# Diagonal blocks of a transposed adjacency matrix by TensorE transpose instead of by load, with a new call order

### Which function is being tuned?

```python
A_norm = relu((A + A.T) * 0.5)                 # the change acts here
D = sum(A_norm, axis=1);  d = where(D > 0, D ** -0.5, 0)
L_norm = eye(N) - d[:, None] * A_norm * d[None, :]
x = x + relu(L_norm @ (layernorm(x) @ W))
# Mamba2: in-projection, convolution of 4 taps, softplus(dt), chunks of 128 with
# decays exp(segsum), state scan, skip, gate, RMS norm, W_out, then W_lin + b_lin
x = x + mamba2(layernorm(x))
```

### What does the change do?

The block on the diagonal of the transposed matrix is no longer loaded; TensorE transposes the block of `adj` into a PSUM bank of its own and VectorE adds it from there, as an addition of its own behind that of the rest of the piece. The mirrors have three banks instead of four. The largest piece of `adj_t` is now 7 blocks (896 columns) instead of 8, and there are six buffers of it instead of five. The early weights (193 KB) are loaded behind all others; their product comes later, on the bank of the diagonals, and waits for all additions. The lists of calls of GpSimd, ScalarE, VectorE and TensorE are reordered throughout; of these only the beginning of TensorE's list is shown.

```diff
-WC_IN_AT, SMALL_AT = 5, 25
+SMALL_AT = 25
+PIECES_T = [(_j, max(_a, _j + 1), _b) for _j, _a, _b in PIECES]
+PIECE_MAX = max(b - a for _, a, b in PIECES_T) * P
-RING = 5
+RING = 6
-        p_mir = bank[LQ:]
+        p_mir, p_diag = bank[LQ:7], bank[7]
...
-                sp.dma_start(S_[:, j, cols], adj[take].rearrange("(p c) -> p c", p=P)).then_inc(piece_in[n], 16)
+                landed = diag_in[j] if a == j else piece_in[n]
+                sp.dma_start(S_[:, j, cols], adj[take].rearrange("(p c) -> p c", p=P)).then_inc(landed, 16)
                 wait(sp, added, n - RING + 1)
-                sp.dma_start(at[n % RING][:, 0:(b - a) * P], adj_t[take].rearrange("(p c) -> p c", p=P)).then_inc(piece_in[n], 16)
-                if n == WC_IN_AT:
-                    sp.dma_start(w_early, early).then_inc(wc_in, 16)
+                _, a, b = PIECES_T[n]
+                take = slice(PIECE_T_AT[n], PIECE_T_AT[n + 1])
+                if a < b:
+                    sp.dma_start(at[n % RING][:, 0:(b - a) * P], adj_t[take].rearrange("(p c) -> p c", p=P)).then_inc(piece_in[n], 16)
                 if n == SMALL_AT:
                     sp.dma_start(w_late[:, :], late).then_inc(w_landed, 16)
+                    sp.dma_start(w_early, early).then_inc(wc_in, 16)
...
             def add(n):
                 j, a, b = PIECES[n]
-                dve.wait_ge(piece_in[n], 32)
-                cols = S_[:, j, a * P:b * P]
-                v_.tensor_tensor(cols, cols, at[n % RING][:, 0:(b - a) * P], ALU.add).then_inc(added, 1)
+                _, first, b = PIECES_T[n]
+                cols = S_[:, j, first * P:b * P]
+                if a == j:
+                    if first < b:
+                        dve.wait_ge(diag_in[j], 16)
+                        dve.wait_ge(piece_in[n], 16)
+                        v_.tensor_tensor(cols, cols, at[n % RING][:, 0:(b - first) * P], ALU.add)
+                    dve.wait_ge(diag_mm, j + 1)
+                    blk = S_[:, j, j * P:(j + 1) * P]
+                    v_.tensor_tensor(blk, blk, p_diag[:, 0:P], ALU.add).then_inc(added, 1)
+                else:
+                    dve.wait_ge(piece_in[n], 32)
+                    v_.tensor_tensor(cols, cols, at[n % RING][:, 0:(b - a) * P], ALU.add).then_inc(added, 1)
...
             def mirror(m):
-                if m == WC_SLOT:
-                    pe.wait_ge(wc_done, 1)
-                wait(pe, mir_done, m - 3)
+                wait(pe, mir_done, m - 2)
...
+            def diagonal_t(j):
+                pe.wait_ge(diag_in[j], 16)
+                wait(pe, added, pieces_to(j - 1) + 1 if j else 0)
+                t_.transpose(p_diag[:, 0:P], S_[:, j, j * P:(j + 1) * P], ident[:, :]).then_inc(diag_mm, 1)
...
             def out_weights():
-                wait(pe, mir_done, WC_SLOT - 3)
+                pe.wait_ge(added, len(PIECES))
...
+            diagonal_t(0)
+            diagonal_t(1)
+            product(0, 2)
+            mirror(0)
+            product(0, 3)
+            mirror(1)
+            diagonal_t(2)
             product(0, 1)
-            mirror(0)
-            product(0, 2)
-            mirror(1)
+            mirror(2)
+            product(0, 0)
+            diagonal_t(3)
+            product(1, 2)
+            product(1, 3)
             product(1, 1)
-            product(0, 0)
-            mirror(2)
-            product(1, 0)
-            out_weights()
-            product(1, 2)
-            product(0, 3)
```

More of the change, by code:

```diff
@@ L55, with places @@
     PIECES += [(_j, _a, _b) for _a, _b in zip(_cut, _cut[1:])]
[L56 to L59, removed]
+PIECES_T = [(_j, max(_a, _j + 1), _b) for _j, _a, _b in PIECES]
+PIECE_MAX = max(b - a for _, a, b in PIECES_T) * P
+def places(pieces):
+    at = [0]
+    for _, a, b in pieces:
+        at.append(at[-1] + (b - a) * P * P)
+    return at
+PIECE_AT, PIECE_T_AT = places(PIECES), places(PIECES_T)
 EARLY = {"W_out_t": DI, "W_lin": F, "norm_w": 2}
@@ L237, in gnn_mamba @@
         aexp_done, aneg_done = sem("aexp_done"), sem("aneg_done")
+        diag_in, diag_mm = [sem(f"diag_in{j}") for j in range(KT)], sem("diag_mm")
         wc_mm, wc_done = sem("wc_mm"), sem("wc_done")
@@ L1024, in _ @@
             add(3)
+            stats(0)
             degree(0)
             normed_x(0)
+            add(4)
+            stats(1)
             diagonal(0)
-            stats(1)
-            add(4)
             add(5)
+            add(6)
             degree(1)
-            normed_x(1)
             diagonal(1)
-            add(6)
             stats(2)
             add(7)
+            normed_x(1)
             stats(3)
@@ L1039, in _ @@
             add(8)
+            normed_x(2)
             diagonal(2)
-            out_weights()
-            normed_x(2)
             add(9)
             stats(4)
+            stats(5)
+            stats(6)
             degree(3)
@@ L1051, in _ @@
             degree(4)
-            stats(6)
+            add(12)
             diagonal(4)
             normed_x(4)
-            add(12)
             add(13)
             degree(5)
+            normed_x(5)
+            diagonal(5)
             add(14)
@@ L1060, in _ @@
             stats(7)
-            normed_x(5)
-            diagonal(5)
+            add(16)
             degree(6)
+            diagonal(6)
+            add(17)
+            normed_x(6)
+            degree(7)
             stats(8)
[L1065 to L1069, removed]
+            diagonal(7)
+            normed_x(7)
             add(18)
-            normed_x(7)
-            diagonal(7)
             stats(9)
@@ L1075, in _ @@
             degree(8)
-            diagonal(8)
             stats(11)
             stats(12)
+            diagonal(8)
             add(19)
+            normed_x(8)
             stats(13)
-            normed_x(8)
+            stats(14)
             degree(9)
             add(20)
-            stats(14)
             diagonal(9)
+            normed_x(9)
+            add(21)
+            degree(10)
             stats(15)
-            normed_x(9)
-            degree(10)
-            add(21)
+            add(22)
             diagonal(10)
             normed_x(10)
-            add(22)
+            add(23)
             degree(11)
+            add(24)
             diagonal(11)
-            add(23)
+            degree(12)
             normed_x(11)
-            add(24)
-            degree(12)
-            add(25)
             diagonal(12)
@@ L1103, in _ @@
             diagonal(13)
+            add(25)
             degree(14)
+            diagonal(14)
             normed_x(13)
-            diagonal(14)
+            degree(15)
             normed_x(14)
-            degree(15)
             diagonal(15)
@@ L1174, in _ @@
             aggr2(2)
+            conv_tap(1, 0, 0)
+            decayed_g(0, 2)
             conv_tap(1, 2, 2)
+            shift2(2)
+            operands(0, 2)
+            conv_tap(1, 2, 1)
+            conv_tap(1, 1, 2)
             next_state(0, 1)
[L1177 to L1181, removed]
             operands(0, 3)
+            conv_tap(1, 2, 0)
             skip(0, 1)
-            decayed_g(0, 2)
+            decayed_g(0, 3)
             conv_tap(1, 1, 1)
-            decayed_g(0, 3)
-            conv_tap(1, 2, 0)
             steps_in(2)
@@ L1203, in _ @@
             link(2, 10)
-            decayed_g(1, 0)
[L1205 to L1208, removed]
-            operands(1, 0)
-            cum_part(2, 3)
-            decayed_g(1, 1)
+            conv_tap(2, 0, 2)
+            cum_part(2, 0)
+            operands(1, 0)
+            operands(1, 1)
+            cum_part(2, 1)
+            cum_part(2, 2)
+            cum_part(2, 3)
+            decayed_g(1, 0)
             next_state(0, 3)
@@ L1215, in _ @@
             residual(3)
-            operands(1, 1)
             stats2(3)
+            decayed_g(1, 1)
+            skip(1, 0)
             aggr2(3)
-            skip(1, 0)
             next_state(1, 0)
+            conv_tap(2, 0, 0)
             mean_square(0)
-            conv_tap(2, 0, 0)
-            decayed_g(1, 2)
+            conv_tap(2, 2, 2)
             shift2(3)
             operands(1, 2)
+            decayed_g(1, 2)
+            next_state(1, 1)
             skip(1, 1)
-            next_state(1, 1)
-            conv_tap(2, 2, 2)
             conv_tap(2, 1, 2)
+            conv_tap(2, 1, 1)
             conv_tap(2, 2, 1)
-            conv_tap(2, 1, 1)
+            conv_tap(2, 1, 0)
             conv_tap(2, 2, 0)
-            conv_tap(2, 1, 0)
+            skip(1, 2)
             operands(1, 3)
+            steps_in(3)
             next_state(1, 2)
-            skip(1, 2)
-            steps_in(3)
             decayed_g(1, 3)
@@ L1262, in _ @@
             cum_part(3, 1)
+            decayed_g(2, 2)
             cum_part(3, 2)
-            decayed_g(2, 2)
+            operands(2, 2)
             cum_part(3, 3)
-            conv_tap(3, 2, 2)
             mean_square(1)
             conv_tap(3, 0, 1)
+            conv_tap(3, 2, 2)
```

(164 more changed lines are left out.)

155 lines of the change are left out of this document (77 added, 78 removed).

### What does the profiler show before the change?

How to read it: one execution, slowest core, us unless ns; L and a number is a source line. 1 busy time by engine, 2 the same in 40 slices (tenths; PEclk the granted TensorE clock), 3 DMA queues, 4 the chain that set the end, 5 groups by cost and what they waited for, 6 DMA issues and landing times.

```text
span 185.2 us, 3403 instructions; the slowest of 8 cores (183.3 to 185.2 us)
## 1 busy us (share of the span) xinstructions
PE 159.1 (86%) x1000; PEld 99.5 (54%) x1000; DVE 131.8 (71%) x431; ACT 119.8 (65%) x312; POOL 80.7 (44%) x116
## 2 busy tenths in 40 slices
PE   0006289998999999999999999898999999999993
PEld 0002035563655565444454576565677867587883
DVE  1534376737858687241985499999999999979772
ACT  2140625396885697114679979999799789885520
POOL 7902113203542467232005054416695368559932
PEclk9999958999999999999999999999999999999997
DMA  5999999999999820000003000040002110031011
GB/s 94 263 299 340 329 320 332 340 317 300 334 292 323 272 75 4 2 0 0 0 0 85 4 0 2 0 90 0 0 4 49 39 57 2 5 87 57 4 57 57
DMA packets 11473, 22.38 MB, mean 121 GB/s; under 512 B 1216, under 2 KB 4416, under 8 KB 11456
## 3 DMA queue, kind: packets, MB, share of 16 engines
q1 hardware_dynamic: 11456, 22.17, 39.8%
HBM read 19.55 MB, written 1.05 MB: 111 GB/s over the span
## 4 chain that ended last, share of the span: by engine, by line
PE 46%; DVE 16%; DMA 13%; ACT 12%; issue 6%; SPq 3%; POOL 2%; DVEq 0%; POOLq 0%; ACTq 0%
PE bank L1336 14%; DMA work<-in_adj_t 13%; PE bank L1406 7%; ACT graph L523 4%; ACT graph L516 4%; PE bank L1463 3%; PE bank L1473 3%; PE bank L1327 3%; DVE graph L950 2%; DVE graph L801 2%; PE bank L1372 2%; PE bank L1359 2%; PE bank L1503 2%; PE bank L1427 2%; DVE x L1015 1%
## 5 line engine op out<-in xcount | busy, mean ns | idle before, releaser
L1336 PE MATMUL bank<-graph,xd 128*128 128x512 f32 x128 | 65.1, 631 | 19.2 <-DVE graph L823 19.1
L1336 PEld LDWEIGHTS bank<-graph,xd 128*128 128x128 f32 x128 | 23.2, 201 | 39.5 <-issue 32.3
L516 ACT ACTIVATE graph<-graph 128x512 f32<-128x512 f32 (+7 forms) x26 | 19.9, 766 | 26.5 <-DVE graph L801 26.4
L364 POOL TENSOR_TENSOR rsd<-deg,half 128x1 f32<-128x1 f32 x16 | 11.8, 740 | 44.6 <-DVE deg L814 44.5
L801 DVE TENSOR_TENSOR graph<-graph,work 128x512 f32<-128x512 f32 (+7 forms) x26 | 22.7, 885 | 10.9 <-DMA work<-in_adj_t 10.9
L950 DVE SCALAR_TENSOR_TENSOR graph<-graph,w_late 128x512 f32<-128x512 f32 x36 | 27.2, 780 | 0.1
L523 ACT ACTIVATE graph<-bank 128x512 f32<-128x512 f32 (+3 forms) x36 | 18.7, 527 | 4.8 <-PE bank L1327 4.8
L1406 PE MATMUL bank<-xnT,w_late 128*128 128x512 f32 x40 | 21.2, 617 | 0.5 <-ACT work L586 0.5
L1327 PEld LDWEIGHTS bank<-ident,graph 128*128 128x128 f32 x120 | 14.4, 143 | 13.5 <-ACT graph L516 6.8
L604 ACT ACTIVATE graph<-bank,ncum 128x128 f32<-128x128 f32 x64 | 18.4, 379 | 2.5 <-PE bank L1429 2.4
L1327 PE MATMUL bank<-ident,graph 128*128 128x128 f32 x120 | 16.9, 279 | 1.3 <-ACT graph L516 1.3
(11 more groups left out here) (114 smaller groups left out, 317.3 us busy)
## 6 DMA issues: line engine op xcount, KB each, us to landing
graph<-in_adj SPq DMA_DIRECT2D x5, 448.0 KB, 11.5
work<-in_adj_t SPq DMA_DIRECT2D x5, 448.0 KB, 14.6
graph<-in_adj SPq DMA_DIRECT2D x5, 384.0 KB, 12.4
work<-in_adj_t SPq DMA_DIRECT2D x5, 384.0 KB, 11.9
graph<-in_adj SPq DMA_DIRECT2D x5, 320.0 KB, 9.8
work<-in_adj_t SPq DMA_DIRECT2D x5, 320.0 KB, 9.5
graph<-in_adj SPq DMA_DIRECT2D x6, 256.0 KB, 6.2
work<-in_adj_t SPq DMA_DIRECT2D x6, 256.0 KB, 6.2
```

The lines of the kernel that those rows point to most:

```text
L364: g_.tensor_tensor(rsd[:, j:j + 1], deg[:, 2, j:j + 1], half[:, 0:1], ALU.pow).then_inc(rsd_done, 1)
L516: a_.activation(cols, cols, ACT.Relu, accum_out=rsp[:, j, slot:slot + 1]).then_inc(relu_done, 1)
L1336: ins = t_.matmul(p_lap[q][:, :], xd[:, k, :], S_[:, k, q * LT:(q + 1) * LT], start=(k == 0), stop=(k == KT - 1))
```

### How fast was the old version?

| | |
|---|---|
| measured | 187.18 us (186.24 to 187.57) |
| the profiled execution | 186.88 us, span 185.2 us |
| TensorE busy | 159.1 us, 86% |
| VectorE busy | 131.8 us, 71% |
| ScalarE busy | 119.8 us, 65% |
| GpSimd busy | 80.7 us, 44% |
| DMA queue of the loads | 22.17 MB, 39.8% of the span |

### What happened to the run time?

Slower: a run takes 1.2% more time than it did.

The changed kernel takes 189.07 us (median of 4 runs, 188.72 to 189.65) against 186.82 us before on the same chip (186.24 to 187.57): 1.0121 of it, with a 95% interval of 1.0093 to 1.0150. It is slower by 2.25 us. On a second chip, used for the experiments, it took 1.0065 of the kernel before (1.0032 to 1.0097).

What follows compares the result with a forecast made beforehand. The prediction took TensorE, not the load, to bound most of the early stage, and VectorE and TensorE to be full behind 110 us. About +1.4 us, with 1.5 us back, left 187.1 us, within 185.0 to 189.2 us.

Steps and rivals of the forecast that it cites:

- up to 110 us the change costs 1.4 us: From the start to 110 us, the sum of what the change adds and saves: about +1.4 us.
- The largest term: 16 transposes added to TensorE at 0.12 us each, about 14 in the full stretch: 1.7 us more.
- A smaller term: The weight product on TensorE moves from a half-speed stretch (0.61 us) to a full-speed one: about 0.2 us less.
- The 0.3 us for three mirror banks in place of four: Up to 110 us, TensorE may wait for ScalarE now and then with one mirror bank fewer: 0.3 us more.
- the new order gives 1.5 us back: Over the whole kernel, the new order of calls saves 1.5 us; TensorE is idle 4.5 of 36 us behind 150 us.
- a quicker end through earlier rows and no half clock: Rival: TensorE's unbroken run starts 2 us sooner, half clock ends sooner, end idle closes: 184.5 us; faster by over 1% 0.29.
- The second block row was to be complete 0.4 us sooner: In the load, two diagonal blocks (0.13 MB) are removed ahead of the second row: some 0.4 us less.

### Why the prediction of no change was wrong

**The outcome.** The change was forecast to leave the time at 187.1 us, within 1%. It took 189.07 us, inside the stated range of 185.0 to 189.2 us but slower than before by 1.2%; slower by over 1% had been given a chance of 0.27.

**The main cause.** The new order of calls behind the graph product makes that part longer: from the first product with the graph weights to the end it took 110.9 us against 108.1 to 108.3 us on most cores of the kernel before. With that order alone put into the kernel before, the part took 110.9 us and the kernel 1.0181 of its time. With the old order put back into the changed kernel, the part took 109.1 to 110.0 us and the kernel 0.9968 of the time before. Of the 2.7 us, 1.8 us lie between the output products of the ninth and of the sixteenth chunk (28.0 us against 26.2 to 26.3), and they came and went with the order in both kernels. The other 0.9 us lie almost all ahead of the ninth chunk. The old order did not take them out of the changed kernel, where a row product and the weight product (1.3 us together) have moved into this part.

**What in the order costs it.** A collision of two engines takes 1.2 of the 2.7 us. VectorE's step for dt took 1.24 us in place of 0.17 and its product with A 0.65 in place of 0.17, each ending within 0.04 us of a GpSimd operation that ran beside it, and TensorE waited 1.21 us for them. With GpSimd's addition held back until both were done, and no call moved, the steps took 0.17 and 0.18 us and the part 109.7 us. Moving TensorE's waiting call behind 1.65 us of other work gained nothing, as the next call that needed VectorE then waited 1.36 us. The other 1.5 us are spread over the new order (0.4 us between the second and third product with the graph weights, 0.4 us more ahead of the ninth chunk, about 0.5 us between the ninth and the sixteenth, 0.1 us at either end) and were not taken apart. The traces point at more such collisions: in this part the same 275 VectorE operations keep VectorE busy for 85.87 us in the kernel before and for 90.38 us with the new order alone. Summed by kind of operation (means of the cores), the increases are 1.3 us on the gating products, 1.2 us on the convolution taps of 512 columns, 1.1 us on the dt steps, 0.7 us on a subtraction behind the running sums (a cast beside it became 1.2 us shorter) and 0.5 us each on the products with A and the steps ahead of dt. All of these but the cast have two inputs in SBUF, while no kind that reads PSUM changed by over 0.05 us. That these longer operations cause the other 1.5 us is not shown.

**What makes the slowest core slower still.** Behind that wait, on two or three of eight cores, the granted clock fell from 2.4 to 1.2 GHz for 3.4 us. On one such core TensorE was busy 1.80 of 3 us in the window before and was then granted 0.79 and 0.64 in the next two. On these cores the ninth to sixteenth chunk took 28.6 to 28.9 us against 28.0, and the whole part 111.7 to 112.8 us against 110.9; the rest of that difference lies behind the sixteenth chunk, where cores without this stretch differ by up to 1 us too. The time is that of the slowest core, so this counts: the median core of the profiled executions went from 184.7 to 185.3 us, the slowest from 185.2 to 187.1. On the second chip, 15 of the 80 core times (ten executions of eight cores) of the changed kernel have a mean granted clock of 0.977 to 0.982, and their median is 187.8 us against 186.7 for the rest. With the old order behind the graph product, and with GpSimd held back, none of 80 has a clock under 0.986. Of the kernel with the wait moved, the profiled execution shows no such stretch, but 14 of 72 core times have 0.977 to 0.979; what brings the fall about is therefore open.

**Step: up to 110 us the change costs 1.4 us.** This had the wrong sign. The third product with the graph weights starts at 107.5 us against 109.5 us (medians of the cores), with the same work ahead of it but for the transposes. The largest term was 1.7 us for 16 transposes on a TensorE that is busy 97 to 99%. One such transpose does take 0.11 us until the next call starts, about what the forecast used, but with the transposes taken out and the diagonal loaded again the first part took 75.2 us, not less than with them (74.9 us on the same chip). The mistake was to read a busy share near 100% as a queue that any new call lengthens. The first two transposes ran while TensorE still waited for its first row; why the others do not show was not settled. A smaller term was misread: the weight product was said to take 0.61 us at half speed and to become 0.2 us shorter. It took 0.61 us at full clock in both kernels. Core 0 of the kernel before, TensorE around that product (busy us, clock, DMA share, GB/s), and the product in the changed kernel, core 1:

```profile
29.30:30.20 0.90, 0.90 (x6) 1.00 1.02 337
```

```profile
76.84 0.61 PE L1375 MATMUL bank<-xnT 128*128 128x128 f32 x4
```

The 0.3 us for three mirror banks in place of four was not measured by itself.

**What shortened the first part.** Up to the first product with the graph weights it went from 76.1 to 73.6 us. With the new early order, the late weights and three mirror banks but the diagonal loaded, it was 75.2 us against 77.3 us with the old ones on the same chip, so these give nearly all of it. Over half of that is moved work: before, 43 of the 64 row products and the weight product stood ahead of that product, after, 42 and none; from its start to the next call's a row product takes 0.86 us and the weight product 0.45 us. This work was not paid again behind it, because it fell into a wait: the ninth chunk's output products begin 74.1 us behind the first product with the graph weights both in the changed kernel and in the kernel before with the new late order, which lacks this work there. In that kernel TensorE waits for the norm:

```profile
78.50 5.32 PE L1338 MATMUL bank<-graph,xd 128*128 128x512 f32 x12
84.82 0.66 PE L1368 MATMUL bank<-ident,xn 128*128 128x128 f32 x4 [1.01 <-ACT xn L545]
```

**Step: the new order gives 1.5 us back.** This was called a guess, and it is the step that decided: behind the graph product the new order takes 2.7 us instead. The row it stood beside, VectorE busy 38.27 of 40 us and TensorE 38.35, says something else: in such a stretch there is no slack to take in a shift of 0.4 us between two engines, so a reordering can lose as well as gain.

**Step: a quicker end through earlier rows and no half clock.** The second block row was to be complete 0.4 us sooner. Its diagonal was corrected at 23.8 us against 22.8 (medians of the cores), and only from the third row on sooner (29.2 against 29.9). TensorE began its products later, at 17.9 us in place of 15.5. The half clock of 22 to 30 us did go (granted 1.00 there), but it had not cost anything visible: in one execution with the old early order four cores had it and reached the first product with the graph weights at 76.8 to 78.6 us, and four had none and reached it at 76.7 to 77.6 us.

### What carries over to other kernels?

Judge a reordering by the engines that are full in the stretch it touches, and look for short VectorE operations with two SBUF inputs that now stand beside a GpSimd operation: a step of 0.17 us can take 1.24. VectorE's busy time over a stretch with the same operations shows it, as no wait does: here 85.87 us became 90.38. When a wait of the engine at the end is filled with other work and comes back at the next call, the engine that it waits for is the one to free. Split such a change at one common mark, here the first product with the graph weights, and compare cores without a clock stretch. Here 2.5 us won and 2.7 us lost were hidden in one number.

### What did the runs show of the hardware?

VectorE operations that read two SBUF tensors were held up by a GpSimd addition or product of 256 or 512 columns that had begun before them. The smallest ended with it (1.24, 0.65 and 1.12 us in place of 0.17). Of the 36 convolution taps of 512 columns on core 5 of the changed kernel, the five that began 0.1 to 0.6 us behind such a GpSimd operation took 1.11 to 1.72 us; the 31 others, among them those that began first and had GpSimd join them, took 0.72 to 0.75 us. Operations with an input from PSUM were not held up: with GpSimd's addition held back, it ran from 151.75 to 153.02 us, and beside it these two took 0.60 us together, 0.34 us each, as where GpSimd was idle (0.33 to 0.35):

```profile
151.88 0.60 DVE L1017 SCALAR_TENSOR_TENSOR graph<-graph,w_late,bank 128x128 f32<-128x128 f32 x2
```

The Trainium skill, "SBUF — State Buffer", section "SBUF: two separate sides", says the port pair shared by the two engines is an exclusive lock, held for a whole instruction, that a VectorE operation with two SBUF inputs needs against a GpSimd operation that reads SBUF. By that rule a VectorE operation that comes second ends behind the GpSimd operation, and the traces agree: the smallest steps end 0.02 to 0.04 us behind it and the held-up taps of 512 columns 0.55 us behind it.

A stretch at half clock costs what the stage behind it is bound by: nothing to be seen early, where TensorE waits for the load (76.8 to 78.6 us up to the first product with the graph weights against 76.7 to 77.6), and 0.6 to 0.9 us for a stretch of 3.4 us between the ninth and the sixteenth chunk (28.6 to 28.9 us against 28.0).
